# An edge loop of a graph network: the weighing of the values in two halves, the copy of the gather indices on ScalarE

**Profiler page.** The page is one execution under the profiler, slowest core; times in us unless marked ns, Lnnn a source line. Parts: engine busy times, 40 slices in busy tenths (PEclk is TensorE's granted clock), DMA queues, the critical chain, the costliest instruction groups (busy, mean ns, idle before and its releaser), DMA issues.

```text
span 5732.0 us, 109329 instructions
## 1 busy us (share of the span) xinstructions
PE 4695.1 (82%) x21799; PEld 3488.3 (61%) x21800; DVE 4035.9 (70%) x7800; ACT 2555.1 (45%) x6983; POOL 3213.7 (56%) x3264
## 2 busy tenths in 40 slices
PE   5979999988879799988999788899899983229990
PEld 3467777777744677777777446777677762217660
DVE  4568888777878688788888787788787878800008
ACT  0155655555610565565555115555565653302210
POOL 2167777777711777777777117777777761140004
PEclk9999999999989899999999899999999995559995
DMA  5477777777733777777777338777777763321214
GB/s 156 146 227 231 231 230 228 230 227 229 227 115 133 233 229 229 229 232 231 230 228 218 116 131 244 229 228 232 229 229 229 231 201 110 113 92 60 90 50 132
DMA packets 555951, 1091.15 MB, mean 190 GB/s; under 512 B 92317, under 2 KB 353869, under 8 KB 555872
## 3 DMA queue, kind: packets, MB, share of 16 engines
q0 software_dynamic: 246976, 814.13, 47.3%
q1 hardware_dynamic: 301696, 269.65, 15.7%
q10 hardware_dynamic: 7200, 6.56, 0.3%
HBM read 969.02 MB, written 122.43 MB: 190 GB/s over the span
## 4 chain that ended last, share of the span: by engine, by line
POOL 39%; issue 26%; PE 16%; DVE 13%; DMA 3%; POOLq 1%; DVEq 1%; ACT 1%; SPq 0%; ACTq 0%
POOL s_ring L869 37%; PE psQ L1047 4%; PE psQ L608 4%; PE psT L622 2%; PE psA L622 2%; DMA s_ring<-kv_dram,s_idxb 2%; PE psA L1131 2%; PE psQ L1075 1%; DVE s_ring L1371 1%; DVE s_ring L1372 1%; DVE s_W L1334 1%; DVE s_zr L1335 1%; DVE s_W L1331 1%; DVE s_W L1330 1%; DVE s_W L1329 1%
## 5 line engine op out<-in xcount | busy, mean ns | idle before, releaser
L869 POOL DMA_INDIRECT s_ring<-kv_dram,s_idxb x2640 | 2872.6, 1088 | 902.4 <-issue 768.1
L1075 PE MATMUL psQ<-s_qring,s_OH 128*128 128x264 f32 x5280 | 1508.0, 412 | 163.0 <-DVE s_prod L1422 143.4
L1131 PE MATMUL psA<-s_W,s_G 128*128 128x272 f32 x5280 | 1509.7, 412 | 96.8 <-DVE psA L1506 92.2
L1416 DVE TENSOR_TENSOR s_prod<-psQ,s_ring 128x1024 f32<-128x1024 f32 x660 | 806.8, 1222 | 687.7 <-DMA s_ring<-kv_dram,s_idxb 490.0
L1075 PEld LDWEIGHTS psQ<-s_qring,s_OH 128*128 128x128 f32 x5280 | 963.2, 197 | 337.6 <-issue 189.7
L1131 PEld LDWEIGHTS psA<-s_W,s_G 128*128 128x128 f32 x5280 | 917.6, 194 | 243.8 <-issue 135.9
L916 ACT ACTIVATE s_G<-s_iota_r,s_ndl 128x128 f32<-128x128 f32 x2640 | 882.3, 392 | 12.9 <-PE psA L1055 10.7
L1431 DVE TENSOR_REDUCE s_alpha<-s_prod 128x32 f32<-128x1056 f32 x660 | 827.1, 1253 | 23.8 <-DVE s_prod L1422 0.3
L969 ACT ACTIVATE s_acc<-psA x1320 | 517.7, 392 | 726.2 <-PE psA L1118 703.6
L1495 DVE TENSOR_TENSOR s_W<-s_ring,s_PP 128x1024 f32<-128x1024 f32 x660 | 806.5, 1222 | 36.9 <-PE psA L1131 15.0
L931 ACT ACTIVATE s_OH<-psG 128x512 f32<-128x512 f32 x660 | 394.0, 597 | 611.1 <-PE psG L1064 609.5
(11 more groups left out here) (235 smaller groups left out, 4477.7 us busy)
## 6 DMA issues: line engine op xcount, KB each, us to landing
s_qring<-qx_dram SPq DMA_DIRECT2D x1320, 132.0 KB
s_ring<-kv_dram,s_idxb POOLq DMA_INDIRECT x2640
qx_dram<-s_ring POOLq DMA_DIRECT2D x75, 521.0 KB, 4.3
kv_dram<-s_ring POOLq DMA_DIRECT2D x75, 512.0 KB, 3.2
s_G<-qx_dram SPq DMA_DIRECT2D x75, 257.0 KB, 2.8
s_res<-res_dram SPq DMA_DIRECT2D x165, 64.5 KB
slots_dram<-s_prod POOLq DMA_DIRECT2D x16, 512.0 KB, 9.6
s_ring<-in_w SPq DMA_DIRECT2D x16, 512.0 KB, 4.6
```

The costliest lines, as they stand in the source:

```text
L869: pool.indirect_dma_start(kv[:, an.r, t, :], None, kv_dram, bass.IndirectOffsetOnAxis(ap=idxb[:, an.r, t:t + 1], axis=0)).then_inc(kv_in[a ...
L1075: last = pe.matmul(psQ[:, j, 0:QW], OH[:, j, :], qring[:, 2 * x.i + h, :], start=True, stop=True)
L1131: last = pe.matmul(here, G[:, q.r, q.i * J + j, :], W[:, q.half, j, :, :].rearrange("p h w -> p (h w)"), start=False, stop=True, skip_grou ...
L1416: dve.tensor_tensor(prod[:, :, :, 0:HD], split(psQ[:, :, 0:D]), split(kv[:, x.r, x.tiles, 0:D]), ALU.mult).then_inc(s["k_used"], 1)
```

**Starting point.**

- time, median of 3 runs: 5718.53 us (5707.18 to 5736.49)
- profiled execution: its time, its span: 5733.96 us, 5732.0 us
- busy: PE: 4695.1 us (82%)
- busy: DVE: 4035.9 us (70%)
- busy: POOL: 3213.7 us (56%)
- busy: ACT: 2555.1 us (45%)
- gathers, L869, x2640: 2872.6 us busy, 1088 ns mean, 902.4 us idle before them
- weighing, L1495, x660: 806.5 us busy, 1222 ns mean

**Task.**

```python
kj = k[src] + e
vj = v[src] + e
alpha = jnp.einsum('ehd,ehd->eh', q[dst], kj) / jnp.sqrt(d)
m = jax.ops.segment_max(alpha, dst, num_segments=n)
ex = jnp.exp(alpha - m[dst])
denom = jax.ops.segment_sum(ex, dst, num_segments=n)
w = ex / (denom[dst] + EPS)
out = jax.ops.segment_sum(w[:, :, None] * vj, dst, num_segments=n)
```

**Change tried.** GpSimd no longer copies the indices of a batch before its first gather; ScalarE does, for the next batch, in iteration 2 behind the weight columns. VectorE's weighing of a quad becomes two instructions of two tiles each. The first half goes ahead of the sums of the scores, except in iteration 1, where both stay behind the maxima; `v_used` is raised by the second.

```diff
@@ GpSimd, edges
                         pool.wait_ge(s["v_used"], x.n + 1)
                         if i == 0:
-                            held(pool)
-                            pool.tensor_copy(idxb[:, an.r, :], srcV[:, ds(x.t, T)]).then_inc(s["idx_done"], 1)
                             pool.wait_ge(s["idx_done"], an.g + 1)
                         held(pool)
@@ ScalarE, edges
+                def copy_indices(bn):
+                    if bn is None:
+                        return
+                    act.activation(idxb[:, bn.r, :], srcV[:, ds(bn.B * T, T)], ACT.Copy).then_inc(s["idx_done"], 1)
...
                         weight_columns(newer)
                         if i == 1:
                             copy_factors(batch(-1))
+                        if i == 2:
+                            copy_indices(batch(1))
                         retire(newer, 0, words[1])
@@ VectorE, edges
-                def weigh(x):
+                def weigh(x, half):
                     if x is None:
                         return
-                    dve.wait_ge(s["g_used"], x.n * 2 - 2 + 2 * RQ)
-                    dve.tensor_tensor(W[:, x.half, :, :, 0:HD], split(kv[:, x.r, x.tiles, D:2 * D]),
-                                      PP[:, x.r, x.tiles, :, 0].unsqueeze(3).to_broadcast([P, J, HEADS, HD]), ALU.mult
-                                      ).then_inc(s["v_used"], 1)
+                    if half == 0:
+                        dve.wait_ge(s["g_used"], x.n * 2 - 2 + 2 * RQ)
+                    two = slice(2 * half, 2 * half + 2)
+                    tiles = slice(x.i * J + 2 * half, x.i * J + 2 * half + 2)
+                    last = dve.tensor_tensor(W[:, x.half, two, :, 0:HD], split(kv[:, x.r, tiles, D:2 * D]),
+                                             PP[:, x.r, tiles, :, 0].unsqueeze(3).to_broadcast([P, 2, HEADS, HD]),
+                                             ALU.mult)
+                    if half == 1:
+                        last.then_inc(s["v_used"], 1)
...
                         edge_term(quad(i))
+                        if i != 1:
+                            weigh(quad(i - LQ), 0)
                         reduce_scores(quad(i))
                         if i == 1:
                             maxima_4(batch(-1))
-                        weigh(quad(i - LQ))
+                            weigh(quad(i - LQ), 0)
+                        weigh(quad(i - LQ), 1)
```

**Forecast.** A loop through ScalarE's index copy and four engines was to bound the kernel: 4.55 + 9.7 + 0.5 + 2.96 + 6.48, plus 0.1, is 24.3 us a batch against 23.2; 1.1 x 165, about 180 us more: 5900 us, 5800 to 5990.

**Effect.** Slower: a run takes 11.7% more time than it did.

The changed kernel takes 6398.21 us (median of four runs, 6375.56 to 6406.56) beside 5727.51 us of the kernel before (median of four, one run more than in the table of before): a ratio of 1.1168, 95% interval 1.1121 to 1.1215. It is slower by 671 us, 4.1 us for each of the 165 batches.

A forecast was written before the change was run, and what follows sets the result against it.

The forecast's parts named there:

- this loop: ScalarE's index copy behind iteration 2's weight columns delays the next gathers, closing through four engines: 24.3 us a batch against 23.2.
- The sum: The batch loop: 4.55 + 9.7 + 0.5 + 2.96 + 6.48 = 24.2 us, plus about 0.1 for the split: 24.3.
- From the product of quad 2 to the first gather: Next batch's gathers start no sooner than 4.55 us after VectorE's product of quad 2 starts, with copy and hand-over.
- From the first gather to the product of quad 1: Eight gathers on GpSimd take 9.7 us, remaining excess some 0.5, and landing of the rows 2.96.
- From the product of quad 1 to that of quad 2: On VectorE, 6.48 us as in the old trace, with about 0.1 us in the loop for the split.
- The two savings: Off GpSimd: index copy and its wait, about 0.7 us a batch, and half the gathers' excess, 1.1; together 1.8.
- If ScalarE came to the copy in time: Copy reached before GpSimd wants it: both savings count up to TensorE's pace, and the kernel takes about 5520 us.
- Halving the weighing should halve that excess: Gathers beginning beside VectorE's weighing run long, about 2.2 us a batch; halving the weighing saves another 1.1.
- The copy taken off GpSimd: GpSimd loses the index copy and the wait behind it, worth about 0.7 us a batch.
- The price of the split on VectorE: VectorE pays one more instruction a quad for the halved weighing, under 0.1 us.

**Why the prediction was right in direction and wrong in size.**

The main cause is where the copy of the indices stands in ScalarE's stream. (A batch is 16 gathers in four quads, 0 to 3; VectorE's product of a quad multiplies its gathered keys by the queries.) ScalarE comes to the copy only at the end of its iteration 2, which runs beside VectorE's product of quad 2; GpSimd can then begin the next batch's gathers 5.14 us after the start of that product, where it had begun 1.90 us after it. The rows of those gathers are what VectorE waits for next, so the delay closes into a loop through ScalarE, GpSimd, the DMA and VectorE, and a batch takes 27.2 instead of 23.2 us, the kernel 6398.21 instead of 5727.51 us. With the copy alone moved to ScalarE, and the weighing left whole, the kernel took 6402.93 us, as much as with the whole change; with the whole change and the copy in iteration 0 it took 5607.44 us.

The prediction named this loop and its order, forecast slower with a chance of 0.80, and gave 5900 us, 5800 to 5990. That step was right. The sum was not: it made the loop 24.3 us, and it is 27.2. The 2.9 us, times 165, are 480 of the 498 us that are missing. Three terms were too small, and behind two of them is one thing for which the sum had no term, TensorE's granted clock:

- **From the product of quad 2 to the first gather: 4.55 us forecast, 5.14 measured.** The work ahead of ScalarE's copy was placed about right: forecast to end at 4.3 us, where the copy itself ended. But only 0.25 us was left for the copy and the hand-over together. From the end of the copy to the start of the gather it is 0.81 us, with the copy on either engine; the old trace showed it as GpSimd's wait behind its own copy, 134.3 us in 165 times (the part of the 902.4 us idle before the gathers that was not issue, 768.1 us). The prediction counted that wait as a saving and forgot it as a cost. 0.6 us a batch.
- **From the first gather to the product of quad 1: 13.2 us forecast (eight gathers, an excess, the landing), 14.4 measured.** The prediction let quad 1's rows decide, as they did in 120 of 147 middle batches of the kernel before. In the changed kernel what came last was TensorE's expansion of the queries, in 142 of 147, and it was 5.85 us from the product of quad 0 to that of quad 1. 1.2 us a batch.
- **From the product of quad 1 to that of quad 2: 6.48 us forecast, with 0.1 for the split, 7.67 measured.** The prediction took a stretch of the old trace in which TensorE was at full clock, as it was in most of the old batches (0.95 or more there in 124 of 147). 1.1 us a batch.

The last two have one reason. A loop that waits leaves TensorE idle, and the granted clock falls with it: it was 0.66 on average (1.00 is 2.4 GHz, 0.50 is 1.2 GHz) between the products of quads 0 and 1, a stretch of 5.96 us in the 136 middle batches with a clock below 0.80 there and of 4.9 us in the 11 others. In that stretch it was 0.63 with the copy alone on ScalarE and 0.52 with the copy in iteration 3 (6999.65 us), both of which wait for the copy; with the split alone and with the copy in iteration 0, which do not, it was 0.99 and 1.00. Sorted by the granted clock of the stretch from quad 1 to quad 2, the changed kernel's batches take 8.38 us below 0.80 (59 batches), 7.39 us from 0.80 to 0.95 (61) and 6.51 us above (27). With the copy in iteration 0 the clock is 1.00 in all 147, and the stretch takes 6.48 us. So the wait for the indices cost 3.24 us a batch by itself and brought a further 1.0 us in the stretch from quad 1 to quad 2, by way of the clock. The Trainium skill, "TensorE: Matmul & The Clock Gate", section "What's actually happening", calls the throttled state the default, which activity releases; the trace agrees, with 0.63 over 5 us that followed a stretch in which TensorE was busy 1.30 of 4.00 us.

The two savings, GpSimd without the copy and the weighing in halves, were also judged too high. If ScalarE came to the copy in time, the prediction took 1.8 us off a batch, limited by TensorE's pace, and had the kernel at about 5520 us; with the copy in iteration 0 a batch is 0.8 us shorter and the kernel takes 5607 us.

- **"Halving the weighing should halve that excess" failed.** A gather that begins beside a weighing lasts longer than the usual 0.946 us. This excess was 2.32 us a batch before, 1.99 with the split alone (5676.47 us, GpSimd copying the indices as before), and 2.38 with the split and the early copy. With the split alone the excess of a lengthened gather is smaller (0.39 us on average, against 0.71), but there are more of them (794 over 1.05 us, against 521): the two halves, with a sum of the scores between them, stand at just the distance at which a gather that the first half held is followed by one that the second half catches, 275 times of 279. That the distance is the cause is read from this trace; no run with another distance was made.
- **The copy taken off GpSimd** was put at 0.7 us a batch; between the split alone and the split with the early copy a batch goes from 22.8 to 22.4 us, 0.4, since the excess grew by as much as 0.4 beside it.
- **The price of the split on VectorE** was put under 0.1 us a quad; it is 2 x 684 - 1222 = 146 ns of busy time, and it did not show in the time: the split alone was 66 us faster than the kernel before (5742.18 us beside it).

**What to carry to other kernels.**

Work that is taken off the pacing engine has to be done on the other one before the pacing engine wants it: place it by the moment of its consumer, well ahead of it where the data allow (in iteration 0 the copy ended some 10 us before the gather that reads it), not where the other engine's stream has room. When such a move can close a loop, sum the loop with the hand-over in it, by every path between two of its events, and with durations from stretches as idle as the new loop will be; a wait put into TensorE's supply may also cost it its clock. And before an instruction that blocks another engine is cut up, compare the distance of the pieces with the period of what they block.

**What the runs showed of the hardware.**

- VectorE's weighing, which reads two operands from SBUF and writes a third, lengthens a gather that GpSimd begins beside it. In the kernel before, 521 of 2640 gathers lasted over 1.05 us, and 495 of them ended 0.83 us, within 0.1, after a weighing had ended. Of 578 gathers that began during the product of the scores, which is as long (1.22 us) but reads one operand from PSUM, none lasted over 0.98 us. The Trainium skill, "SBUF — State Buffer", section "SBUF: two separate sides", says that a VectorE instruction with two SBUF inputs and a GpSimd one that reads SBUF lock each other out for the whole instruction. The trace agrees in one direction. In the other it does not: a weighing that begins 0.07 us after a gather lasts its usual 1.22 us, the longest of the 660 being 1.295 us, and VectorE stood idle before the 660 for only 36.9 us in all.

```profile
3018.98 0.94 POOL L869 DMA_INDIRECT s_ring<-kv_dram,s_idxb  x1 [0.30 <-issue]
3019.05 1.22 DVE L1495 TENSOR_TENSOR s_W<-s_ring,s_PP 128x1024 f32<-128x1024 f32 x1
```

- The hand-over of the indices, from the end of the copy to the start of the first gather, took 0.81 us on average, over the middle batches, in every kernel in which GpSimd waited for it, with the copy on GpSimd or on ScalarE.
